# Interleaving the attention layers, with a row-tiled key and query projection, key masking by DMA and new engine orders

## What was changed

The 24 items are taken in a new order that mixes layers (`0a` is tile 0 in layer one, `-` an empty stage), with the pipeline's depth kept. GpSimd gathers four tiles first and then four columns a stage, with a clear of scratch ahead of pairs. Keys and queries come from one projection: for each group, 64 rows of weights give 128 columns (queries and keys), so that the two groups' matmuls use different rows of the array. The masked keys are no longer products with a mask: `kh` is zeroed once, and eight DMAs an item copy each head's 16 rows of keys to their place. The variance operation is gone (the square is scaled, and an extra column of `sq` holds the epsilon), the residual is clipped at minus its bias in one operation, `vbd` has two buffers in place of three, the returned `xn` is computed a stage later, and every engine's order in a stage is new. The reload of embeddings is in four pieces. `over_groups`, `maximum`, `subtract`, `exp` and `turned` are as before.

```diff
+ORDER = "0a - 1a - 2a - 0b 3a 1b 4a 2b 5a 0c 6a 1c 7a 3b 4b 2c 5b 6b 7b 3c 4c - 5c 6c 7c".split()
+ITEMS = [(int(s[0]), "abc".index(s[1])) for s in ORDER if s != "-"]
+START = [m for m, s in enumerate(ORDER) if s != "-"]
+SLOTS = len(ITEMS)
+LAST = START[-1]
+STAGES = LAST + 6
+ITEM_AT = {m: n for n, m in enumerate(START)}
+NEXT = [ITEMS.index((t, l + 1)) if l + 1 < L else None for t, l in ITEMS]
+SOURCE = [ITEMS.index((t, l - 1)) if l else None for t, l in ITEMS]
+FINALS = [n for n in range(SLOTS) if NEXT[n] is None]
+LAST_IN = max(m for m, n in ITEM_AT.items() if SOURCE[n] is None)
+AWAITED = (1, 2)
+TURN_IN = {0: -1, 1: 0, 2: 2, 3: 5}
+EARLY = 3
...
+        kh = [sb(f"kh{i}", [P, H, PAIRS, F], F32, front) for i in range(2)]
...
+            def move_keys(n):
                 i = n % 2
-                if n < 3:
+                if n < 2:
+                    sp.wait_ge(S["kh_zeroed"], 2)
+                    sp.wait_ge(S["vbd_zeroed"], 2)
+                for g in range(G):
+                    sp.wait_ge(S["kq_ready"], G * n + g + 1)
+                    for h in range(H):
+                        src = E * (1 - g) + HD * h
+                        dst = E * g + HD * h
+                        sp.dma_start(kh[i][dst:dst + HD, h, :, :].rearrange("p a f -> p (a f)"),
+                                     kq[i][src:src + HD, g, :]).then_inc(k_moved[i], 16)
+            def store_values(n):
+                i = n % 2
+                if n >= 2:
+                    sp.wait_ge(v_loaded[i], 64 * (n // 2))
+                sp.wait_ge(S["v_ready"], 2 * n + 2)
+                sp.dma_start(v_dram[i], v[i][:, :, :, :].rearrange("p e g a -> p (e g a)")).then_inc(v_stored[i], 16)
...
-                    store_embeddings(m + 1)
+                for n in at(m):
+                    move_keys(n)
+                if m == MLP0:
+                    for u in range(UB, UB + 2):
+                        load_unit(u)
+                for n in at(m - 1):
+                    spread_values(n)
+                for n in at(m):
+                    store_values(n)
+                for c in input_at(m):
+                    store_embeddings(ITEMS[c[1]][0])
...
+            def gather(c):
+                pool.indirect_dma_start(emb[:, c, :], None, table,
+                                        bass.IndirectOffsetOnAxis(xi[:, c:c + 1], 0)).then_inc(gathered[c // RB], 16)
+            pauses = itertools.count()
+            def pause():
+                k = next(pauses)
+                if k >= 1:
+                    pool.wait_ge(S["spaced"], k)
+                pool.memset(raw[:, 0, :, :], 0.0).then_inc(S["spaced"], 1)
+            def gathers(m, part):
+                first = RB * PROLOGUE + GATHERS_A_STAGE * (m - GATHER0) + 2 * part
+                if m < GATHER0 or first >= RB * NT:
+                    return False
+                gather(first)
+                gather(first + 1)
+                return True
...
+            def root(m):
+                for n in at(m - 4):
+                    pool.wait_ge(S["sqs_ready"], n + 1)
+                    if n >= 1:
+                        pool.wait_ge(S["xn_ready"], n)
+                    pool.tensor_tensor(rstd[:], sqs[:], mhalf[:], ALU.pow).then_inc(S["rstd_ready"], 1)
             def stages(m):
-                if 2 <= m + 3 < NT - 1:
-                    gather(m + 3)
-                if NT <= m + 2 < SLOTS:
-                    c = m + 2
+                biased = [n for n in at(m - 1) if n >= EARLY]
+                lowered_back = [c for c in returned_at(m) if c in LOWERED_BY_POOL]
+                if m <= ROOT_FIRST:
+                    root(m)
+                if gathers(m, 0) and not biased:
+                    pause()
+                for n in biased:
+                    rows = r[n % 4]
+                    pool.wait_ge(S["r_max"], 2 * n + 2)
+                    pool.tensor_tensor(rows[:], rows[:], over_groups(bo_b[:, layer(n), :]), ALU.add
+                                       ).then_inc(S["rb_ready"], 1)
+                if gathers(m, 1) and (not at(m - 4) or m <= ROOT_FIRST):
+                    pause()
+                if m > ROOT_FIRST:
+                    root(m)
+                for c in lowered_back:
+                    i = item_of(c) % XB
                     pool.wait_ge(S["x_ready"], X_COUNT[c])
...
+                    pool.tensor_tensor(xl[:, i, :], x[:, i, :], xh[:, i, :], ALU.subtract).then_inc(S["xl_ready"], 1)
                 for u in units_at(m + 1):
                     if not lowered_by_dve(u):
                         lower_unit(u)
             pool.wait_ge(S["idx_step"], 4)
-            for t in range(2):
-                gather(t)
             pool.wait_ge(S["mhalf_ready"], 1)
+            for c in range(RB):
+                gather(c)
+            for c in range(RB, RB * PROLOGUE, 2):
+                pause()
+                gather(c)
+                gather(c + 1)
+            pause()
...
+            def copy_keys_and_queries(n):
+                act.wait_ge(S["kq_done"], n + 1)
+                if n >= 2:
+                    act.wait_ge(S["s_done1"], n - 1)
+                for g in range(G):
+                    act.activation(kq[n % 2][:, g, :], bank[g][:, :], ACT.Identity, bias=kq_bias[:, layer(n), g:g + 1],
+                                   scale=kq_cols[:, L, g:g + 1]).then_inc(S["kq_ready"], 1)
...
             def stages(m):
...
+                ahead = units_at(m + 1)
+                for n in at(m):
+                    copy_keys_and_queries(n)
+                for n in at(m - 2):
                     for a in range(2):
-                        turned(m - 2, a)
-                ahead = units_at(m + 1)
+                        turned(n, a)
+                for n in at(m - 4):
+                    act.wait_ge(S["cen_ready"], n + 1)
+                    if n >= 1:
+                        act.wait_ge(S["sqs_ready"], n)
+                    act.activation(sq[:, :, 0:E], cen[:, :, :], ACT.Square, scale=ROOT).then_inc(S["sq_ready"], 1)
...
+            def clip_residual(n):
+                rows = r[n % 4]
+                dve.wait_ge(S["vr_done"], n + 1)
+                for a in range(2):
+                    dve.tensor_tensor(rows[:, 2 * a:2 * a + 2, :],
+                                      bank[2 + a][:, :].rearrange("p (a c) -> p a c", a=2)[:, :, P:2 * P],
+                                      nbr_b[:].rearrange("p (o c) -> p o c", o=1).to_broadcast([P, 2, P]),
+                                      ALU.max).then_inc(S["r_max"], 1)
+            def normalized(n):
+                dve.wait_ge(S["rstd_ready"], n + 1)
+                if n >= 1:
+                    dve.wait_ge(S["xt_done"], X_COUNT[("returned", n - 1)])
+                dve.tensor_tensor(xn[:], cen[:], rstd[:].rearrange("p (a o) -> p a o", o=1).to_broadcast([P, RB, E]),
+                                  ALU.mult).then_inc(S["xn_ready"], 1)
             def stages(m):
...
+                for n in at(m - 3):
+                    denominators(n)
+                    normalize(n)
+                for n in at(m - 5):
+                    normalized(n)
+                for n in at(m - 4):
+                    output_relu(n)
+                    output_mean(n)
+                    center(n)
+                for n in at(m):
+                    clip_residual(n)
+                for c in input_at(m):
+                    if not awaited(c):
+                        scale_embeddings(ITEMS[c[1]][0])
+                for n in at(m - 4):
                     dve.wait_ge(S["sq_ready"], n + 1)
-                    dve.tensor_reduce(sqs[:], sq[:], AX.X, ALU.add).then_inc(S["sqs_ready"], 1)
-                    dve.wait_ge(S["sqs_ready"], n + 1)
                     if n >= 1:
                         dve.wait_ge(S["rstd_ready"], n)
-                    dve.tensor_scalar(var[:], sqs[:], 1.0 / E, EPS, ALU.mult, ALU.add).then_inc(S["var_ready"], 1)
-                if live(m) and not input_at(m):
-                    add_residual_bias(m)
+                    dve.tensor_reduce(sqs[:], sq[:], AX.X, ALU.add).then_inc(S["sqs_ready"], 1)
+                for n in at(m - 1):
+                    if n < EARLY:
+                        rows = r[n % 4]
+                        dve.wait_ge(S["r_max"], 2 * n + 2)
+                        dve.tensor_tensor(rows[:], rows[:], over_groups(bo_b[:, layer(n), :]), ALU.add
+                                          ).then_inc(S["rb_first_ready"], 1)
+                for n in at(m - 6):
+                    if NEXT[n] is None:
+                        logit(n)
+                for n in at(m - 1):
+                    maximum(n, 0)
+                    subtract(n, 0)
+                for n in at(m - 3):
+                    output_sum(n)
+                for n in at(m - 1):
+                    maximum(n, 1)
+                    subtract(n, 1)
+                for c in returned_at(m):
+                    if c in LOWERED_BY_DVE:
```

(171 more changed lines are left out.)

571 lines of the change are left out of this document (209 added, 362 removed).

## The program it belongs to

```python
B, F, V, E, H, L = (2048, 32, 6250, 64, 4, 3)   # HD = 16, D1, D2 = 1024, 512
emb = tables[jnp.arange(F), Xi] * Xv
att = emb
for l in range(L):
    o = mha(att, Wqkv[l], bqkv[l], Wo[l], bo[l])     # 4 heads, softmax(q k^T / 4) v, projected by Wo
    o = o + jax.nn.relu(att @ Wr.T + br)
    o = jax.nn.relu(o)
    att = layer_norm(o, gamma, beta)
att_logit = att.reshape(B, -1) @ Wf + bf
h = jax.nn.relu(emb.reshape(B, -1) @ W1 + b1)
h = jax.nn.relu(h @ W2 + b2)
return att_logit + h @ Wd + bd
```

## The kernel as it stood

| | us |
|---|---|
| time, median of 3 runs | 390.81 (390.3 to 391.17) |
| the profiled execution's own time | 391.63 |
| its span on the slowest core | 389.8 (the eight: 385.7 to 389.8) |
| busy: TensorE matmul, VectorE, GpSimd, ScalarE | 322.8, 281.2, 260.9, 225.7 |

### Its profile

The page is one execution under the profiler, slowest core; times in us unless marked ns, Lnnn a source line. Parts: engine busy times, 40 slices in busy tenths (PEclk is TensorE's granted clock), DMA queues, the critical chain, the costliest instruction groups (busy, mean ns, idle before and its releaser), DMA issues.

```text
span 389.8 us, 11321 instructions; the slowest of 8 cores (385.7 to 389.8 us)
## 1 busy us (share of the span) xinstructions
PE 322.8 (83%) x4648; PEld 279.8 (72%) x4648; DVE 281.2 (72%) x516; ACT 225.7 (58%) x375; POOL 260.9 (67%) x242
## 2 busy tenths in 40 slices
PE   0245488786768999999899999999999999999794
PEld 0234376565556988777787888778888899999784
DVE  2335245472849788888888888889899998678761
ACT  1726356564244677777777777877776745443410
POOL 4888888888896477777667777666766982634100
PEclk9986559699695799999999999999999999999899
DMA  3514324332120211295212111111111436244200
GB/s 65 89 21 99 75 53 96 80 69 78 40 69 20 64 56 57 58 308 206 85 43 65 35 56 56 44 42 56 56 58 56 140 134 211 66 158 146 71 2 0
DMA packets 35187, 31.01 MB, mean 80 GB/s; under 512 B 15808, under 2 KB 28224, under 8 KB 34880
## 3 DMA queue, kind: packets, MB, share of 16 engines
q1 hardware_dynamic: 33088, 28.19, 23.5%
q0 software_dynamic: 2048, 2.10, 3.8%
HBM read 21.89 MB, written 8.39 MB: 78 GB/s over the span
## 4 chain that ended last, share of the span: by engine, by line
DVE 31%; POOL 25%; issue 17%; PE 15%; ACT 9%; DMA 1%; POOLq 0%; DVEq 0%; SPq 0%; ACTq 0%
POOL emb L304 16%; POOL raw L303 7%; DVE cen L612 4%; DVE s L560 4%; ACT v L424 3%; DVE ysum L608 3%; DVE y L599 3%; DVE smax L554 3%; ACT x L379 3%; PE bank L790 3%; DVE xn L702 2%; PE bank L792 2%; PE bank L791 2%; DVE r L638 2%; PE bank L920 2%
## 5 line engine op out<-in xcount | busy, mean ns | idle before, releaser
L318 POOL TENSOR_SCALAR kh<-kt,hmask 128x512 f32<-128x512 f32 x76 | 60.2, 810 | 52.5 <-ACT kt L438 52.5
L304 POOL DMA_INDIRECT emb<-in_tables,xi x64 | 63.6, 994 | 18.9 <-issue 15.0
L341 POOL TENSOR_TENSOR rstd<-var,mhalf 128x8 f32<-128x8 f32 x24 | 39.6, 1651 | 25.6 <-DVE var L677 23.6
L920 PE MATMUL bank<-vbd,pt 128*32 128x68 f32 x1536 | 55.8, 305 | 0.8 <-issue 0.8
L920 PEld LDWEIGHTS bank<-vbd,pt 128*32 128x32 f32 x1536 | 47.5, 123 | 6.4 <-issue 6.3
L385 ACT ACTIVATE pr<-s 128x512 f32<-128x512 f32 x48 | 29.3, 632 | 35.6 <-DVE s L560 34.8
L748 PE MATMUL bank<-xh,wh 128*128 128x512 f32 x48 | 25.2, 526 | 17.2 <-DVE y L599 9.3
L790 PE MATMUL bank<-eth,uh 128*128 128x256 f32 x128 | 37.3, 292 | 0.1
L829 PE MATMUL bank<-kh,q 64*32 64x128 f32 x1536 | 36.6, 297 | 0.2
L702 DVE TENSOR_TENSOR xn<-cen,rstd 128x512 f32<-128x512 f32 x24 | 23.9, 994 | 17.5 <-POOL rstd L341 17.5
L792 PE MATMUL bank<-eth,ul 128*128 128x256 f32 x128 | 36.2, 283 | 0.0
(11 more groups left out here) (94 smaller groups left out, 872.2 us busy)
## 6 DMA issues: line engine op xcount, KB each, us to landing
raw<-in_W SPq DMA_DIRECT2D x20, 512.0 KB, 4.0
v_scratch<-v SPq DMA_DIRECT2D x24, 256.0 KB
vbd<-v_scratch SPq DMA_DIRECT2D x96, 64.0 KB
emb_rows<-emb SPq DMA_DIRECT2D x16, 128.0 KB
emb<-emb_rows SPq DMA_DIRECT2D x1, 2048.0 KB, 11.6
emb<-in_tables,xi POOLq DMA_INDIRECT x64
w<-in_Wall SPq DMA_DIRECT2D x2, 240.0 KB
bo_b<-in_bo SPq DMA_DIRECT2D x2, 96.0 KB
```

What stands on the lines that cost most here:

```text
L304: pool.indirect_dma_start(emb[:, c, :], None, table, bass.IndirectOffsetOnAxis(xi[:, c:c + 1], 0)).then_inc(gathered[t], 16)
L318: last = pool.tensor_scalar(kh[m % 2][:, :, h, :], kt[:].rearrange("p (a f) -> p a f", f=F), hmask[:, h:h + 1], 1.0, ALU.mult, ALU.mult)
L341: pool.tensor_tensor(rstd[:], var[:], mhalf[:], ALU.pow).then_inc(S["rstd_ready"], 1)
L920: last = pe.matmul(bank[6 + a // 2][F * p4:F * p4 + F, c:c + VC], pt[n % 2][:, g, F * pair:F * pair + F], vbd[n % 3][:, p4, :, PQ * g + a] ...
```

## A guess before measuring

GpSimd's gathers were to pace the start, then stages, before bound by a VectorE-ScalarE loop, to run cheaper: 62 + 12 x 9.0 + 8 x 9.6 + 4 + 5 + 89, about 345 us of span, so 347 us, range 333 to 365.

## Measured

The edit saved 4.0% of the run time.

The changed kernel takes 374.93 us (373.3 to 376.28, 4 runs) against 390.77 us before: a ratio of 0.960, 95% interval 0.955 to 0.966. It is faster, by 16 us and not by the 44 us that were forecast, and the time lies above the range of 333 to 365. The profiled execution took 376.28 us, and its span on the slowest core is 374.2 us.

The account below looks back on a forecast made before the run.

Parts of the forecast that it names:

- The step that failed: the start: GpSimd's prologue of 32 gathers and 12 clears, about 53 us, then the first root; tile 0, layer 2 values at about 62 us.
- The empty stage: One pipeline stage without an item, among the 20 items after the start, put at about 4 us.
- 20 items and the empty stage: From about 62 us to the tail: 12 stages of 9.0 us, 8 turning embeddings of 9.6, 4 empty, 5 contention.
- 5 us of contention: In the stages after the start: the remaining gathers, four a stage, cost some 5 us.
- the tail: From the last item's values to the kernel's end: 89 us, which the change hardly touches.
- The rival of the prediction: Interleaved items wait for each other or eight key copies; every stage 12 us, sum 395 us; chance of slower 0.05.

## Looking back

### Why the prediction was wrong in its size

**What the 16 us are.** The main cause of the measured gain is not the interleaving but the cheaper regular stages, that is, the steps from item to item once the pipeline is full. An item is one tile in one layer, and the copy of its values, once a stage, marks its time. With the items put back into the order by layers and the gathers placed as before, all else changed, the kernel took 374.38 us, the same as the changed kernel's 374.93 us, against some 391 us before. In that version the 16 steps from the eighth item to the last took 143.4 us (134.2 to 277.6) on core 0 and 149.0 us on its slowest core 3, in place of 162.9 us (137.8 to 300.7), and start and tail stayed within 4 us. What in the stages made them cheaper is argued from their parts and not shown one by one: VectorE's variance operation (1,078 ns) is gone, the masks (25 us of 84.8 us on GpSimd) are gone, the key and query projection takes 0.90 us in place of 1.55, and every engine's order is new. The row tiling has a small share: undone by itself it cost 0.6 us of TensorE's time an item but 2 us over the 16 steps (379.76 us in all, against 376.04 us in a range of 372 to 383 us). How VectorE's relief, GpSimd's and the orders divide the rest was not tried, nor was the interleaving with the stages of before. In the changed kernel itself the interleaving shifts the gain: on its slowest core 8 us lie before the eighth item and 7 us in the 16 steps.

The Trainium skill, TensorEngine Tiling (Array Packing), Theoretical Speedup, gives up to twice the speed for a dimension of at most 64. The trace agrees in kind, with 0.90 us for the six matmuls that took 1.50 us with full rows.

**The step that failed: the start.** The prediction let GpSimd set the start: 32 gathers and 12 clears until about 53 us, then the first root (GpSimd's part of an item's layer norm), and the fourth item (tile 0, layer two) with its values at 62 us. Measured were 84.3 us on the slowest core, core 3, and 71.8 us on core 5. (The four cores of one die, here 0 to 3, were 12 us longer in the median than the other four in the profiled run; the longer ones are called the disturbed die here, the others the quiet die.) GpSimd finished that series, with one clear more than was counted, at 55 us, but its first root then waited for its input from VectorE (`sqs`, the sums of squares) until 58 us on the quiet core 5 and 68 us on core 3. The root's row in core 5's chain (start, us), and core 3's waits for `sqs` in 20 to 95 us (in total, times, longest):

```profile
58.10 1.67 POOL rstd L419
...
POOL rstd L419 <- DVE sqs L769: 15.1, 2, 13.4
```

And from the root to the values of that item in layer two, for which the prediction left 9 us, passed 13.7 us on core 5 and 16.1 us on core 3. So the quiet core's 10 us are 2 of GpSimd's series, 3 of waiting and 5 of a longer way from root to values. Two things stood in the place of the series on GpSimd.

1. *A chain of latencies.* The first three items travel with an empty stage between them, and from one to the next pass 14 to 15 us for a round through the engines (28.1, 42.0, 57.2 and 71.8 us are the first four items' values on core 5). With the gathers and clears left out and plain loads in their place the fourth item came at 70 to 75 us, with two key copies in place of eight at 71 to 72 us on the quiet die, and with both at 67 to 73 us. In this last version the first root started at 55 to 61 us with nothing ahead of it on GpSimd. Neither the gathers nor the 4.9 us of eight copies in a row are the main part of it; the round itself is. This is 10 us of the miss.
2. *The disturbed die.* Its fourth item came at 79 to 84 us, against 72 to 73 us on the quiet die. While gathers run, TensorE on the four cores of one die stops within bursts of matmuls that wait for nothing, and VectorE and ScalarE start late without a releaser in the profile. The two dies at the same matmuls (weight loads on core 0, then on core 5; the timeline):

```profile
41.80 1.91 PEld L982 LDWEIGHTS bank<-vbd,pt 128*32 128x32 f32 x53 [0.45 <-issue]
43.96 0.34 PEld L982 LDWEIGHTS bank<-vbd,pt 128*32 128x32 f32 x3 [0.25 <-issue]
44.90 0.24 PEld L982 LDWEIGHTS bank<-vbd,pt 128*32 128x32 f32 x3 [0.60 <-issue]
45.64 0.38 PEld L982 LDWEIGHTS bank<-vbd,pt 128*32 128x32 f32 x5 [0.50 <-issue]
...
41.36 1.92 PEld L982 LDWEIGHTS bank<-vbd,pt 128*32 128x32 f32 x64
```

With the gathers and the clears left out there was not one such stop on any core in the first 140 us, and the dies were alike. In the order by layers with gathers placed as before, cores 4 to 7 had at least as many stops (18 to 23 of over 400 ns each in the first 140 us) as the disturbed die of the changed kernel (12 to 20), and were no longer than the others: there the start waits for gathers, and such losses vanish in the wait. By the eighth item the disturbed die is 10 to 19 us behind core 5 on the changed kernel (121 to 130 us against 111). The stops are not all of it: the granted clock was lower there too (a mean of 0.69 of full speed on core 0 and 0.89 on core 5 between 42 and 57 us, so core 0 spent more of that stretch at the lower of its two levels), and how the loss divides between stops, late starts and clock was not separated. The time is that of the slowest core, so this is what pushed it out of the range: a quiet core's 354.7 us lies inside it.

**The empty stage** was put at 4 us. The step across it took 19.0 us, where one stage takes 9, so it cost as much as a full stage, 10 us. That the whole stretch from the fourth item on still came out near is partly luck: 20 items and the empty stage were to take 194 us with 5 us of contention, and took 195.3 us on core 5 and 201.1 us on core 3. The 5 us stood on no row; the gathers and clears cost 8 us between the fourth and the eighth item (39.8 us with them, 31.6 us without), and the other steps, most of them at 8.3 to 9.3 us, made up for both; the tail was to take 89 us and took 88.8. The sum with what was measured: 84.3 + 201.1 + 88.8 = 374.2 us, and forecast were 62 + 194 + 89 = 345.

**Why the interleaving gives back what it wins.** On the quiet core 5 it brings the eighth item to 111.3 us, 23 us sooner than the order by layers with the same stages (134.2 on core 0). But from there to the last item it takes 155.8 us against 143.4. Its steps are 8.3 to 9.3 us, but 10.1 us where a tile's input is scaled, turned and split, 10.0 us where a finished tile's logit is computed on VectorE (two operations of 0.68 us), 10.2 us where the first reloaded embeddings are turned, and 19.0 us across the empty stage. In the order by layers inputs and that work lie in the start and in the tail, where engines wait anyway. On the slowest cores of both, core 3, 4 us are won up to the eighth item (129.8 against 134.1) and 3 in the tail, and 7 lost between (155.6 against 149.0), and the sum is nil. The rival of the prediction, a stage of 12 us throughout, did not come.

The Trainium skill, Perfetto Trace Analysis, Optimization Strategy, says that a kernel with several regimes may gain from interleaving them. Here the quiet cores agree (354.7 to 358.4 us against 365.3 to 374.5 us for the cores in the order by layers) and the slowest core does not (374.2 against 374.5 us of span).

**Two copies in place of eight** took the time to 365.64 us, though the start of a quiet core moved by some 3 us only: the disturbed die came through it with less loss (its fourth item at 73 to 76 us, not 76 to 83), and the 16 later steps took 153 to 156 us in place of 155 to 160. Those later steps show where a long series of issues costs: with eight copies SyncE's queue issued without a pause from 165 to 187 us on the quiet core 5, so that the first piece of the reloaded embeddings was issued at 172.0 us and landed at 177.1 us, and TensorE waited for it (the row is of 174.4 to 231 us; last, the idle time and what ended it):

```profile
L1007 PE MATMUL bank<-ident,emb 128*128 128x128 f32 x24 | 3.7, 277 | 1.0 <-DMA emb<-emb_rows 1.0
```

With two copies it was issued at 168.3 us, and that step took 9.1 us on all eight cores in place of 9.6 to 12.7 us. The Trainium skill, Trainium Kernel Development and Optimization, Key Constraints, says that issuing DMAs from several engines saves the sequencer's issue time alone. The 4.9 us of eight issues split over two queues would be some 2.5 us, an estimate from the measured series; no run tried it.

### What to carry to other kernels

Before interleaving work into a start that waits for data, count the round trip of the first items through all engines: if their dependent stages leave nothing to overlap, the start is a chain of latencies, and a faster or earlier supply changes little (some 3 us of 72 here). Work that is moved out of a waiting stretch lands in a full one: price it there, empty stages at the full rate. Count a queue's issues against the length of a stage. And a wait in the start hides disturbances that a tight chain passes on to the slowest core, so look at all cores' spans, not at one.

### What the runs showed of the hardware

- Copies of 32 KB between partitions mostly took 0.51 to 0.59 us each to issue from one queue, one every 0.62 us; the first item's scores started 2.0 to 2.7 us after the start of the eighth issue, and 7 us after that of the first.
- With indirect gathers running, the four cores of one die, not always the same, showed stops of 0.4 to 1.3 us within bursts of matmuls (12 to 20 a core in the first 140 us of the changed kernel, none on the other die), and none at all without gathers and clears. They go with these; which of the two does it, and how, is open. The kernel before had such stops too (1 to 13 a core on cores 4 to 7, none on the others), and its dies were alike (medians of 386.4 and 386.1 us).
- Two matmuls of 64 rows each on the two halves of the array overlapped: six took 0.90 us, and six with all 128 rows 1.50 us.
